# Sums of attention scaled by ScalarE instead of VectorE, in a transformer kernel on 8 cores

## The edit

VectorE keeps the reciprocals. The multiplication goes to ScalarE, as four activations of 128x64, each with the reciprocal of one head as its scale for each row. It becomes a step of its own, "scale_out", in the order of ScalarE. The places of nearly all steps of the layers are new numbers, since the list has 52 more steps and was laid out anew; of that table, only the entries of three steps are shown.

```diff
@@ -164,6 +164,7 @@
                 at(slot + 0.3, "max", i, pair)
             at(slot + 0.66, "shift", i)
             at(last + 0.88, "normalise", i)
+            at(last + 0.9, "scale_out", i)
             at(last + 1.21, "turn", i)
             at(last + 1.62, "out", i)
             if SWEEPS[i][0] == LAST:
...
-        "normalise": (496, 509, 512, 543, 560, 564, 580, 584, 757, 760, 807, 861, 864, 894, 923, 927, 967, 968, 996, 999,
-        1025, 1027, 1041, 1043, 1251, 1307, 1318, 1348, 1383, 1385, 1424, 1447, 1474, 1477, 1520, 1524, 1543, 1546, 1559,
-        1561, 1763, 1770, 1815, 1864, 1868, 1894, 1910, 1915, 2099, 2102, 2135, 2143),
+        "normalise": (498, 499, 513, 546, 564, 565, 586, 590, 764, 766, 811, 865, 866, 900, 936, 940, 983, 984, 1014, 1017,
+        1045, 1048, 1063, 1066, 1275, 1333, 1334, 1372, 1412, 1416, 1474, 1475, 1511, 1512, 1547, 1548, 1581, 1584, 1598,
+        1601, 1804, 1810, 1851, 1894, 1909, 1936, 1956, 1961, 2146, 2151, 2188, 2194),
+        "scale_out": (501, 502, 515, 548, 566, 570, 589, 591, 767, 770, 829, 871, 874, 903, 942, 946, 992, 993, 1022, 1025,
+        1047, 1051, 1065, 1067, 1285, 1338, 1345, 1382, 1415, 1419, 1479, 1481, 1514, 1516, 1557, 1560, 1583, 1586, 1600,
+        1603, 1812, 1815, 1854, 1903, 1912, 1939, 1958, 1963, 2149, 2153, 2190, 2195),
-        "turn": (500, 515, 517, 546, 566, 568, 585, 587, 767, 768, 829, 871, 874, 905, 933, 936, 975, 984, 1000, 1005, 1028,
-        1032, 1044, 1045, 1268, 1323, 1326, 1362, 1390, 1405, 1429, 1451, 1492, 1497, 1528, 1530, 1547, 1550, 1562, 1564,
-        1773, 1783, 1830, 1870, 1874, 1897, 1917, 1919, 2103, 2117, 2142, 2145),
+        "turn": (504, 519, 520, 551, 573, 574, 592, 594, 775, 778, 843, 880, 881, 913, 947, 953, 996, 997, 1027, 1028, 1053,
+        1054, 1068, 1069, 1291, 1344, 1348, 1396, 1425, 1438, 1489, 1496, 1525, 1526, 1564, 1566, 1588, 1589, 1604, 1605,
+        1816, 1821, 1856, 1913, 1921, 1941, 1964, 1966, 2154, 2158, 2193, 2197),
...
@@ -1639,7 +1643,7 @@
 
             def turn_out(i):
 
-                pe.wait_ge(out_normed, number("normalise", i))
+                pe.wait_ge(out_normed, number("scale_out", i))
                 for p in range(2):
                     mm = pe.transpose(bank[5 + i % 2][:, tok(p)], attn_out[:, i % 2, tok(p)], ident[:, :])
                 mm.then_inc(out_turned, 1)
@@ -1978,6 +1982,17 @@
                 if b >= PBUFS:
                     act.wait_ge(block_used, b - PBUFS + 1)
                 nc.scalar.activation(probs_block[:, b % PBUFS, :], bank[2 + b % SBUFS], ACT.Exp).then_inc(block_exp, 1)
+
+            def scale_out(i):
+
+                sums = bank[5 + i % 2][:, 0:HPG * VC].rearrange("p (h d) -> p h d", h=HPG)
+                act.wait_ge(sums_inv, number("normalise", i))
+                if i >= 2:
+                    act.wait_ge(out_turned, number("turn", i - 2))
+                for h in range(HPG):
+                    ins = nc.scalar.activation(attn_out[:, i % 2, h * HD:(h + 1) * HD], sums[:, h, 0:HD], ACT.Identity,
+                                               scale=sum_rec[:, i % 2, h:h + 1])
+                ins.then_inc(out_normed, 1)
 
             def out_features(i):
 
@@ -2070,6 +2085,8 @@
                     high_part(*key)
                 elif part == "probs":
                     block_probs(*key)
+                elif part == "scale_out":
+                    scale_out(*key)
                 elif part == "out":
                     out_features(*key)
                 elif part == "top_exp":
@@ -2517,12 +2534,9 @@
 
                 out_sums = bank[5 + i % 2][:, 0:HPG * VC].rearrange("p (h d) -> p h d", h=HPG)
                 dve.wait_ge(block_used, FIRST_BLOCK[i + 1])
+                if i >= 2:
+                    dve.wait_ge(out_normed, number("scale_out", i - 2))
                 nc.vector.reciprocal(sum_rec[:, i % 2, :], out_sums[:, :, HD]).then_inc(sums_inv, 1)
-                dve.wait_ge(sums_inv, number("normalise", i))
-                if i >= 2:
-                    dve.wait_ge(out_turned, number("turn", i - 2))
-                nc.vector.tensor_tensor(attn_out[:, i % 2, :].rearrange("p (h d) -> p h d", h=HPG), out_sums[:, :, 0:HD],
-                                        sum_rec[:, i % 2, :].unsqueeze(2).broadcast_to([P, HPG, HD]), ALU.mult).then_inc(out_normed, 1)
 
             def choose(l, h):
                 nt = len(half_tiles(h))

```

More of the change, by code:

```diff
@@ L413 @@
         "context_high": (0, 161),
-        "ln_stats": (3, 7, 77, 101, 114, 151, 236, 287, 300, 349, 369, 468),
-        "ln_rsqrt": (5, 10, 80, 104, 120, 152, 239, 289, 305, 353, 371, 475),
+        "ln_stats": (3, 7, 77, 101, 114, 151, 236, 287, 300, 349, 370, 454),
+        "ln_rsqrt": (5, 10, 80, 104, 120, 152, 239, 289, 305, 353, 372, 481),
         "keys_high": (4, 260),
-        "ln_norm": (6, 15, 83, 108, 124, 154, 243, 292, 308, 355, 372, 527),
+        "ln_norm": (6, 15, 83, 108, 124, 154, 243, 292, 308, 355, 373, 536),
         "x_high": (9, 20, 89, 113, 128, 159, 310, 359),
@@ L420 @@
         "context_low": (1, 168),
-        "x_low": (11, 23, 90, 117, 129, 166, 311, 360),
+        "x_low": (11, 23, 90, 117, 129, 166, 311, 361),
         "constants": (43,),
         "keys_low": (14, 170),
-        "context_rows": (13, 22, 29, 50, 318, 322, 367, 373),
+        "context_rows": (13, 22, 29, 50, 318, 322, 368, 374),
         "spread": (16, 24, 26, 194, 222, 226),
-        "context_max": (17, 25, 36, 53, 320, 324, 370, 377),
-        "maxima_out": (31, 59, 328, 381),
+        "context_max": (17, 25, 36, 53, 320, 324, 371, 378),
+        "maxima_out": (31, 59, 328, 382),
         "place": (21, 27, 30, 204, 229, 231),
-        "maxima": (28, 56, 327, 379),
-        "context_scores": (35, 37, 40, 45, 47, 60, 61, 65, 68, 75, 329, 330, 332, 341, 345, 385, 391, 393, 404, 407),
+        "maxima": (28, 56, 327, 380),
+        "context_scores": (35, 37, 40, 45, 47, 60, 61, 65, 68, 75, 329, 330, 332, 341, 345, 386, 392, 394, 399, 402),
         "absolute_sums": (12,),
-        "context_probs": (38, 41, 44, 48, 51, 62, 64, 69, 73, 79, 331, 333, 337, 344, 350, 390, 396, 398, 409, 412),
-        "context_values": (42, 52, 54, 57, 63, 71, 78, 82, 84, 85, 335, 338, 348, 352, 354, 403, 410, 414, 422, 426),
+        "context_probs": (38, 41, 44, 48, 51, 62, 64, 69, 73, 79, 331, 333, 337, 344, 350, 391, 397, 400, 403, 407),
+        "context_values": (42, 52, 54, 57, 63, 71, 78, 82, 84, 85, 335, 338, 348, 352, 354, 406, 412, 417, 420, 422),
         "mean": (19,),
         "mean_scale": (32,),
-        "context_normal": (67, 88, 358, 440),
-        "context_features": (72, 94, 363, 443),
-        "context_turn": (70, 91, 361, 442),
+        "context_normal": (67, 88, 358, 438),
+        "context_features": (72, 94, 364, 444),
+        "context_turn": (70, 91, 362, 442),
         "query_weights_high": (81,),
         "absolute_max3": (33,),
-        "stage_out": (74, 96, 105, 146, 227, 283, 296, 343, 365, 448),
+        "stage_out": (74, 96, 105, 146, 227, 283, 296, 343, 366, 447),
         "values_of2": (87, 100),
-        "add": (76, 99, 112, 148, 234, 285, 297, 346, 368, 461),
+        "add": (76, 99, 112, 148, 234, 285, 297, 346, 369, 452),
         "ternary": (34, 39),
@@ L489 @@
         "turn3_out": (291, 294, 336, 342),
[3 rows of a table removed]
[L493 to L501, removed]
[5 rows of a table removed]
-        "rotate": (386, 387, 392, 411, 413, 423, 425, 441, 452, 486, 473, 488, 586, 578, 590, 615, 625, 653, 646, 719, 730,
[4 rows of a table removed]
@@ L512 @@
-        "rope": (388, 395, 401, 415, 420, 428, 435, 459, 466, 492, 485, 504, 591, 581, 599, 619, 656, 664, 648, 723, 739, 747,
[4 rows of a table removed]
-        "high": (399, 402, 405, 421, 437, 446, 451, 467, 477, 505, 513, 529, 606, 598, 603, 657, 667, 673, 665, 733, 748, 773,
[4 rows of a table removed]
-        "ones_beside_values": (394,),
-        "low": (406, 408, 416, 427, 445, 456, 479, 483, 499, 520, 524, 555, 638, 611, 632, 660, 676, 678, 682, 740, 765, 777,
[4 rows of a table removed]
-        "values_out": (464, 434, 607, 742, 832, 977, 1174, 1261, 1338, 1491, 1715, 1788, 1849, 1981, 2031, 2027),
@@ L529 @@
-        "rows": (419, 429, 433, 438, 450, 462, 469, 474, 498, 501, 510, 511, 532, 535, 548, 551, 679, 686, 692, 699, 710, 720,
[5 rows of a table removed]
-        "max": (430, 432, 436, 449, 465, 472, 491, 495, 502, 507, 516, 518, 539, 547, 552, 558, 683, 689, 696, 705, 714, 726,
[5 rows of a table removed]
-        "shift": (444, 454, 482, 514, 522, 526, 553, 563, 693, 709, 732, 763, 801, 844, 862, 885, 924, 929, 941, 969, 994,
-        1001, 1014, 1024, 1200, 1235, 1250, 1274, 1313, 1347, 1380, 1400, 1420, 1444, 1483, 1488, 1506, 1518, 1534, 1544,
@@ L543 @@
-        1717, 1734, 1759, 1795, 1827, 1845, 1866, 1886, 2042, 2075, 2100, 2124),
-        "block": (453, 455, 471, 481, 484, 519, 521, 525, 530, 559, 562, 569, 695, 697, 707, 713, 717, 725, 728, 737, 758,
[6 rows of a table removed]
```

(98 more changed lines are left out.)

## The computation

```python
def _attention(x, wq, wk, wv, wo, cos, sin, causal_bias):
    ...
    scores = jnp.einsum('bhqd,bhkd->bhqk', q, k) / jnp.sqrt(jnp.asarray(HD, x.dtype))
    scores = scores + causal_bias
    attn = jax.nn.softmax(scores, axis=-1)
    out = jnp.einsum('bhqk,bhkd->bhqd', attn, v)
    out = out.transpose(0, 2, 1, 3).reshape(b, s, NH * HD)
    return out @ wo
...
for l in range(L):
    res = x
    h = _rms(x, ln1_w[l])
    h = _attention(h, wq[l], wk[l], wv[l], wo[l], cos, sin, causal_bias)
    x = jnp.clip(res + h, -100.0, 100.0)
    res = x
    h = _rms(x, ln2_w[l])
    h = _moe(h, wr[l], wg[l], wu[l], wd[l])
    x = jnp.clip(res + h, -100.0, 100.0)
```

## The kernel as it stood

| what | value |
|---|---|
| median of 3 runs | 683.11 us |
| profiled execution, its own time | 684.13 us |
| profiled execution, span of the slowest core | 682.4 us |
| TensorE busy | 620.3 us (91%) |
| VectorE busy | 518.6 us (76%) |
| ScalarE busy | 338.1 us (50%) |
| GpSimd busy | 275.1 us (40%) |
| chain that ended last | TensorE 71%, VectorE 16%, ScalarE 3% |

### One profiled run, no edit

How to read it: one execution, slowest core, us unless ns; L and a number is a source line. 1 busy time by engine, 2 the same in 40 slices (tenths; PEclk the granted TensorE clock), 3 DMA queues, 4 the chain that set the end, 5 groups by cost and what they waited for, 6 DMA issues and landing times.

```text
span 682.4 us, 16071 instructions; the slowest of 8 cores (678.1 to 682.4 us)
## 1 busy us (share of the span) xinstructions
PE 620.3 (91%) x5892; PEld 529.8 (78%) x5897; DVE 518.6 (76%) x1412; ACT 338.1 (50%) x741; POOL 275.1 (40%) x387
## 2 busy tenths in 40 slices
PE   2998799669898899999999999999999989789888
PEld 1887584438687798889899788989998879557768
DVE  4657666876899999998489999976999745785553
ACT  2233545014466645766435676754576633264331
POOL 6622570211485426675103576740157340351000
PEclk9999997798989999999999999999999998999899
DMA  7400000002023100001041100002301003700220
GB/s 203 138 1 1 0 2 0 1 0 101 1 67 152 28 1 15 16 2 33 2 140 57 32 15 3 2 32 75 113 28 29 2 32 102 266 5 2 93 94 5
DMA packets 13286, 32.31 MB, mean 47 GB/s; under 512 B 2917, under 2 KB 6143, under 8 KB 13082
## 3 DMA queue, kind: packets, MB, share of 16 engines
q1 hardware_dynamic: 13210, 31.28, 14.5%
HBM read 31.21 MB, written 0.07 MB: 46 GB/s over the span
## 4 chain that ended last, share of the span: by engine, by line
PE 71%; DVE 16%; issue 5%; POOL 3%; ACT 3%; DMA 1%; SPq 0%; POOLq 0%; DVEq 0%
PE psum L1636 9%; PE psum L1703 5%; PE psum L1294 5%; PE psum L1604 5%; PE psum L1574 5%; PE psum L1611 4%; PE psum L1296 4%; PE psum L1295 4%; PE psum L1729 3%; PE psum L1371 3%; PE psum L1663 3%; DVE q_parts L2501 2%; DVE negmax L2513 2%; PE psum L1717 2%; PE psum L1475 2%
## 5 line engine op out<-in xcount | busy, mean ns | idle before, releaser
L1980 ACT ACTIVATE probs_block<-psum 128x512 f32<-128x512 f32 x136 | 78.9, 599 | 58.3 <-PE psum L1611 49.9
L2513 DVE TENSOR_REDUCE negmax<-psum 128x2 f32<-128x1024 f32 (+3 forms) x104 | 87.0, 847 | 9.9 <-PE psum L1584 4.9
L1244 POOL TENSOR_TENSOR q_shift<-ident,negmax 64x256 fp32r<-64x256 f32 x104 | 67.9, 653 | 60.2 <-issue 27.2
L1231 POOL TENSOR_TENSOR rot_sin<-rot_sin,rope 128x256 f32<-128x256 f32 x80 | 61.8, 772 | 68.4 <-DVE rot_sin L2486 67.3
L1636 PEld LDWEIGHTS psum<-v_ones,probs_block 128*64 128x64 f32 x2176 | 67.4, 138 | 10.6 <-issue 7.0
L1636 PE MATMUL psum<-v_ones,probs_block 128*64 128x65 f32 x2176 | 74.0, 224 | 0.2 <-ACT big L1986 0.2
L1232 POOL TENSOR_TENSOR rot_cos<-rot_cos,rot_sin 128x256 f32<-128x256 f32 (+1 forms) x88 | 64.6, 734 | 6.9
L2501 DVE TENSOR_TENSOR q_parts<-rot_cos,q_parts 64x256 fp32r<-64x256 f32 (+1 forms) x112 | 61.3, 547 | 3.4 <-ACT q_parts L1972 0.8
L1604 PE MATMUL psum<-q_parts,k_high 128*128 128x512 f32 x136 | 59.9, 441 | 0.9 <-ACT probs_block L1980 0.7
L1574 PE MATMUL psum<-k_high,q_parts 128*128 128x512 f32 (+3 forms) x208 | 55.7, 350 | 4.8 <-DVE negmax L2513 4.2
L1294 PE MATMUL psum<-x_high,w_high 128*128 128x256 f32 x192 | 57.0, 297 | 0.9 <-issue 0.3
(11 more groups left out here) (385 smaller groups left out, 1574.2 us busy)
## 6 DMA issues: line engine op xcount, KB each, us to landing
stream<-in_expert_w SPq DMA_DIRECT2D x32, 384.0 KB, 3.8
stream<-in_expert_w SPq DMA_DIRECT2D x8, 768.0 KB, 6.8
aw<-in_attn_w SPq DMA_DIRECT2D x16, 224.0 KB, 2.5
wo_sb<-in_wo SPq DMA_DIRECT2D x4, 512.0 KB, 3.3
rope<-in_rope SPq DMA_DIRECT2D x1, 1024.0 KB, 4.8
nv_space<-in_nvw SPq DMA_DIRECT2D x1, 768.0 KB, 11.3
work<-in_l1wq SPq DMA_DIRECT2D x1, 512.0 KB
work<-in_l1wk SPq DMA_DIRECT2D x1, 512.0 KB
```

The costliest lines, as they stand in the source:

```text
L1244: ins = pool.tensor_tensor(q_shift[HD:P, g, :, cols], ident[mine, mine].unsqueeze(1).broadcast_to([HD, HPG, HD]), negmax[mine, i % 3, :].u ...
L1980: nc.scalar.activation(probs_block[:, b % PBUFS, :], bank[2 + b % SBUFS], ACT.Exp).then_inc(block_exp, 1)
L2513: nc.vector.tensor_reduce(negmax[:, i % 3, 2 * pair:2 * pair + 2], scores, AX.X, ALU.max, negate=True).then_inc(max_done, 1)
```

## Timing with the edit

New time over old: 1.0133, so slower.

The changed kernel takes 693.45 us (median of 5 runs, 690.08 to 695.03) against 684.57 us of the kernel before beside it. The ratio is 1.0133, with an interval of 1.0111 to 1.0155: 1.33% or 9.1 us slower. The ratios leave out runs in which the cores of one die were granted a lower clock, as in one of the five of the kernel before (736.45 us), so they are not exactly the quotients of the medians.

What follows compares the result with a forecast made beforehand. TensorE was taken to set the pace from 230 to 500 us. The terms summed as 683.1 - 3 + 3 = 683.1 us; the prediction was 683.2 us, range 677.5 to 689.5.

Steps and rivals of the forecast that it cites:

- 3 us on: Added time at TensorE's transposes, in the last layer and at the tail, because ScalarE stands between a sweep's sums and its transpose.
- has room for on average: ScalarE was said to have average room for the 208 activations, 1.26 us a sweep and 65 us in all.
- the way to the other side: Bursts of four activations delay exponentials TensorE wants next: 14 us at worst, about 6 after the order's slack, giving 689 us.
- The price of one activation: On ScalarE, 0.31 us for 64 columns, estimated from 0.475 us for 256 columns and 0.367 us for 128.
- The longer way to the transposes: From reciprocal to transpose a sweep gets 1.26 - 0.42 = 0.83 us longer, plus any exponential in front.
- The relief of VectorE: 52 multiplications of 0.425 us, 22.1 us in all, leave VectorE.
- 3 us off: Time saved as a lighter VectorE shortens TensorE's waits before transposes of normed rows (4.9 us) and for maxima (4.2 us).
- an uneven remainder: What the new order of steps was expected to leave beside the likeliest case of no difference; no separate size given.

## Review

### Why the prediction was wrong

**The main cause.** The kernel became 1.33% slower (693.45 us against 684.57) because ScalarE makes the products of a sweep in four short activations. They keep it busy twice as long as one over the same elements, 46.3 us against 23.4 in all, and have the products ready later, 0.93 us after their start against 0.47. With one activation of 128x256 instead of four of 128x64, which leaves out the reciprocals of three heads and is otherwise the same kernel, it took 685.83 us, ratio 1.0014, so 8.1 of the 9.1 us are theirs. In the old order of the steps the same exchange gave back 8.8 us (ratio 1.0162 to 1.0034).

**How it reaches TensorE.** On the eight cores of the changed kernel TensorE's transposes waited 3.1 to 3.2 us for ScalarE's products, and 0.4 us with one activation. Its next scores waited 1.4 us for exponentials, against 0.4 to 0.9. Before, both waits were at most 0.7 us. So of the waits that the profile names, the one for the products grew most, and the activations that make them hold 3.3% of the chain that ended last between 206 and 650 us. The waits come to less than the 8.1 us; the rest was not traced to single waits.

**The step that failed** is the term "3 us on" for ScalarE standing in between, taken because ScalarE "has room for on average". Its idle time is real, 45% of the span even after. But room on average does not help where TensorE comes to a step before ScalarE has made what that step needs. In one stretch between two output projections ScalarE was busy for 82% of 22.7 us, 73% of 20.9 with one activation; two pairs of transposes that stood until the products were made held up the scores behind them by 0.8 us, and the stretch took 1.8 us longer (22.1 us in the kernel before). The term should have been about 9 us. The prediction named both ways: the transposes in this term, and exponentials held up as the way to the other side (689 us). The second was sized with 0.2 us for half of the 136 blocks less a slack that was assumed and not read.

**The price of one activation** was put at 0.31 us for 64 columns and measured 0.327. What that costs the engine was put at 4 x 0.31 = 1.26 us per sweep, 65 us in all. That was too much: eight in a row take 1.75 us in the timeline, so one starts about (1.75 - 0.33) / 7 = 0.20 us after the other, and all fill 46.3 us. Two of 256 columns take 0.84 us, the second starting 0.84 - 0.47 = 0.37 us after the first. A quarter of the columns thus takes over half of the time, and four short ones take about 0.8 us of the engine for what one long one does in 0.37. The Trainium skill, "ScalarE: Activation LUTs", section "Rules for kernel authors", gives about 0.3 us for each activation (with a 128x1 operand as its bias; here it is the scale) and 0.83 ns per element; by it an estimate for 64 columns is 0.35 us and for 256 it is 0.51. The trace agrees within 0.04 us for one instruction's duration (0.327 and 0.473); the start-to-start distances are smaller. The same table puts multiplications on VectorE and not ScalarE, and the times here point the same way: 0.424 us for VectorE's one of 128x256, 0.473 for ScalarE's.

**The longer way to the transposes** was put at 0.83 us per sweep. From the first start to the last end four activations take about 3 x 0.20 + 0.33 = 0.93 us, against 0.42 for VectorE's one, so 0.5 us longer. It shows: TensorE's transposes waited 3.1 us for ScalarE, against 0.6 us for VectorE before. But a loss of this size comes without it too. With VectorE multiplying and ScalarE making four activations that nobody read, the kernel took 700.33 us (ratio 1.0226); with ScalarE only waiting for the reciprocals at that place, 691.78 us (1.0105). There ScalarE's occupied time alone, 55.4 us of it, is worth 1.21%, 8.3 us, and TensorE waited 5.2 us for exponentials. In the changed kernel it waited 1.4 us for them, so that result does not carry over in its size. How much of the loss in the changed kernel goes through the exponentials and copies and how much through its transposes was not separated.

**The relief of VectorE** came as forecast in its work: 52 multiplications are gone and VectorE's busy time fell from 518.6 to 499.6 us. The "3 us off" did not come against the kernel before: TensorE waited 4.9 us for normed rows and 4.2 us for maxima before, and 5.1 and 4.1 us after. In the new order alone a lighter VectorE does shorten the second: with the multiplication on VectorE the wait for maxima was 5.6 to 6.8 us on the eight cores, in the changed kernel 3.7 to 4.2. So the relief only made up for what the new order had added. VectorE instead waits longer for the sums, 21.6 us against 13.4. Nor did the exchange gain where it was cheapest: in the old order, with one activation of 0.475 us for one multiplication of 0.425, the kernel took 686.99 us, ratio 1.0034.

**The order of the steps** was forecast to leave "an uneven remainder". It is not the cause of the loss: with four activations the new order measured 1.0133 and the old 1.0162. It isn't neutral either: with the multiplication put back on VectorE, the new order took 690.71 us, 0.84% over the old one (0.55 to 1.14%). Of this the longer wait for maxima, 6.7 us against 4.2, is a part; for the rest the cause is open. An order that fits one division of the work does not fit another.

### What to carry to other kernels

An engine that is busy half of the span on average can still hold up the one that sets the pace: price work that moves to it by what waits for its result and by what stands behind it in its own order, not by its average room. Count instructions, not elements: four instructions of a quarter of the width took twice the engine time of one. When work moves and the order changes with it, measure both alone; here the order was worth 0.3% or less with the new division and cost 0.84% with the old.

### What the runs showed of the hardware

- Activations of 128x64 out of PSUM in a row overlap: each took 0.327 us from start to end, and eight took 1.75 us. The same reading SBUF and writing bf16, where each four wait for the four ahead, filled 55.4 us for 208 instead of 46.3. The Trainium skill, "Advanced Engine Details and Errata", section "The Read-Write Bubble", says that ScalarE and VectorE do not overlap the memory latency of one instruction with the next and recommends large tiles. The trace agrees that there is a cost per instruction (0.20 us apart at 64 columns, 0.37 at 256). It also shows one activation starting before the end of the one ahead is reported.
- Cores that run one program in one execution part by what clock they are granted. In the new order with VectorE's multiplication three cores had a mean granted clock of 0.990 to 0.992 and spans of 680.4 to 681.6 us, and five had 0.975 to 0.980 and 686.6 to 689.3 us. The windows of the first and the second core, in the last layer:

```profile
590.00:640.00 50.00, 42.68 (x440) 30.65 (x444) 32.67 (x101) 25.72 (x66) 18.81 (x33) 1.00 0.10 35
```

```profile
590.00:640.00 50.00, 44.73 (x421) 30.88 (x422) 30.64 (x88) 23.87 (x62) 18.23 (x32) 0.90 0.21 72
```

The second was granted 0.90 there, so part of the stretch at 1.2 instead of 2.4 GHz, and ended 7.7 us later, 4.1 of which arose behind 559 us. Little of the 0.84% of that kernel lies here. In all four of its runs the cores with a mean clock of 0.985 took 685.6 us in the mean (8 of them), and those of the kernel before beside them 680.4 (29), which is 5.2 us or 0.76%. The loss of the changed kernel does not lie in the clock either: at 0.985 its cores took 688.4 us in the mean (20), 8.0 us or 1.2% over the 680.4.
- The clock can mislead a comparison of two stretches. In the changed kernel five cores were granted 0.93 between 224 and 250 us and three 1.00. From the first output projection to the second the five took 93.7 to 94.0 us and the three 92.9 to 93.0, so 1 us went with the clock. With one activation instead of four the stretch took 90.9 to 91.0 us on the seven cores at 1.00, which is 2 us less at the same clock.
